# Maxima split between the score pairs, VectorE's work in smaller pieces, and expert tiles fetched at loaded addresses

### What is the reference?

```python
xn = layernorm(x)
x = x + attention(xn, w_qkv, w_out) + b_out + fp4_ffn(xn)      # gate, up, down quantized in blocks of 16
xn = layernorm(x)
x = x + attention(xn, Wq, Wk, Wv, Wo, biases) + moe(xn)

def moe(xf):                                    # E = 8 experts, K = 2, hidden width 512
    gates = softmax(relu(xf @ Wr1 + br1) @ Wr2 + br2)
    tg, ti = top_k(gates, 2); tg = softmax(tg / 2)
    out = silu(xf @ Ws1 + bs1) @ Ws2 + bs2      # shared expert
    for e in range(8):
        h = silu(xf @ We1[e] + be1[e]) @ We2[e] + be2[e]
        out = out + sum(tg * (ti == e))[:, None] * h
    return out
```

### What was edited?

- In a slot the order of pairs was scores, scores, maxima, maxima. It becomes scores, maxima, scores, maxima. A place "m" behind the first maxima is new for VectorE.
- VectorE's longer pieces (quantization, norm statistics, the split of q and k, the router) are cut into shorter ones, with the same operations, at "m" and "c"; several helpers move by a slot.
- `xsort` rows have 130 columns: the token's number and its first expert ride along. Rows are cleared by 32 DMAs that ScalarE issues in turns a and b of batch 0, not by 16 of SyncE ahead of them.
- SyncE fetches each expert tile with plain DMAs at an address that it loads into a register: one for the weights, one for the 256 rows. VectorE works out, for each tile, where its rows belong; GpSimd scatters them into `y2`, two planes in token order. The end then reads `y2` with two plain DMAs for each batch.
- The first expert tile comes in slot 6 of the last turn a, not in slot 0.

```diff
-NZERO = ROWS // (16 * P)
+XW = P + 2
+ZR = 8
+NZERO = ROWS // (ZR * P)
+PLANE = B * T + 1
+FIRST_TILE = 6
...
             # TensorE, turn a (turn b likewise)
                     work_a(b, k, "a")
+                    if b >= 1:
+                        maxima(1, b - 1, k, 0)
                     if b <= LAST:
                         score_pair(0, b, k, 1)
                     work_a(b, k, "b")
                     if b >= 1:
-                        maxima(1, b - 1, k)
+                        maxima(1, b - 1, k, 1)
                     flush_sums()
                     if b <= LAST:
                         pending.append((slot_of(0, b, k), 0, b, k))
-                    else:
-                        tile_step(k)
+                    elif k >= FIRST_TILE:
+                        tile_step(k - FIRST_TILE)
...
             # ScalarE
+            def clear_rows(i):
+                if i < NZERO:
+                    act.dma_start(xsort[i * ZR * P:(i + 1) * ZR * P, :].rearrange("(p r) c -> p (r c)", p=P),
+                                  hs[:, 0:3, :].rearrange("p c t -> p (c t)")[:, 0:ZR * XW]).then_inc(zero_out, 16)
...
             # VectorE
             def tile_in(i):
                 bank = from_ring(("T", i))
                 dve.tensor_copy(xgT[i % 2], bank[:, 0:TS]).then_inc(ring_free, 1)
+                dve.tensor_scalar(plane[i % 2][:, :], xg[i % 2][:, :, P + 1], t_exp[:, i:i + 1], float(PLANE), ALU.not_equal, ALU.mult)
+                dve.scalar_tensor_tensor(no_token[i % 2][:, :], xg[i % 2][:, :, P], 0.0, aside[:, i, :], ALU.is_equal, ALU.mult)
+                dve.drain()
+                dve.tensor_tensor(plane[i % 2][:, :], plane[i % 2][:, :], xg[i % 2][:, :, P], ALU.add)
+                dve.drain()
+                dve.tensor_tensor(y_row[:, i, :], plane[i % 2][:, :], no_token[i % 2][:, :], ALU.add).then_inc(y_row_ready, 1)
...
             def turn_a(b):
                 for k in range(SLOTS):
                     work_a(b, k, "a")
+                    if b >= 1:
+                        maxima(1, b - 1, k, 0)
+                    work_a(b, k, "m")
                     work_a(b, k, "b")
                     if b >= 1:
-                        maxima(1, b - 1, k)
+                        maxima(1, b - 1, k, 1)
                     work_a(b, k, "c")
...
             # GpSimd
-            pool.wait_ge(scattered, 16 * 8 * B)
-            pool.wait_ge(tiles_ready, 1)
             for i in range(NTILE):
-                fetch_weights(i)
-                fetch_tokens(i)
-            pool.wait_ge(tiles_ready, 2)
-            pool.wait_ge(y_out[0], 16 * ((NTILE + 1) // 2))
-            pool.wait_ge(y_out[1], 16 * (NTILE // 2))
-            for b in range(B):
-                fetch_results(b)
+                scatter_results(i)
...
+            def scatter_results(i):
+                pool.wait_ge(y_row_ready, i + 1)
+                ring_read(pool, ("TO", i))
+                for h in range(2):
+                    pool.indirect_dma_start(out=y2[:, :], out_offset=bass.IndirectOffsetOnAxis(ap=y_row[:, i, h:h + 1], axis=0),
+                                            in_=yo[i % 2][:, h * P:(h + 1) * P], in_offset=None).then_inc(y_out[i % 2], 16)
...
             # SyncE
+            def fetch_weights(i):
+                first = sp.value_load(w_row[0:1, i:i + 1], min_val=0, max_val=(E - 1) * P)
+                if i >= NW:
+                    sp.wait_ge(ring_full, ring.at(("TO", i - NW))[1] + 1)
+                sp.dma_start(wbuf[i % NW], wmoe[bass.ds(first, P), :]).then_inc(w_in[i % NW], 16)
+
+            def fetch_tokens(i):
+                first = sp.value_load(x_row[0:1, i:i + 1], min_val=0, max_val=ROWS - TS)
+                if i >= 2:
+                    sp.wait_ge(ring_full, ring.at(("T", i - 2))[1] + 1)
+                    sp.wait_ge(y_row_ready, i - 1)
+                sp.dma_start(xg[i % 2], xsort[bass.ds(first, TS), :].rearrange("(h p) c -> p h c", p=P)).then_inc(xg_in[i % 2], 16)
...
+            fetch_weights(0)
             for i in range(NTILE):
...
+                fetch_tokens(i)
+                if i + 1 < NTILE:
+                    fetch_weights(i + 1)
+            sp.wait_ge(y_out[0], 32 * ((NTILE + 1) // 2))
+            sp.wait_ge(y_out[1], 32 * (NTILE // 2))
             for b in range(B):
+                if b >= 2:
+                    sp.wait_ge(summed, b - 1)
+                for c in range(2):
+                    first = c * PLANE + 1 + b * T
+                    sp.dma_start(yb[b % 2][:, c, :, :], y2[first:first + T, :].rearrange("(t p) c -> p t c", p=P)).then_inc(yb_in[b % 2], 16)
```

More of the change, by code:

```diff
@@ L321, in ffn_down, with maxima @@
                 done.then_inc(ring_full, 1)
-            def maxima(l, b, u):
+            def maxima(l, b, u, i):
                 g, t = u // NT, u % NT
-                if t == 0:
+                if i == 0 and t == 0:
                     pe.wait_ge(max_in[l][g], (b + 1) * N_MAX)
[L328 to L333, removed]
+                bank, full = to_pair(("M", l, b, u, i))
+                for j in range(2):
+                    r = slice(32 * (2 * i + j), 32 * (2 * i + j) + 32)
+                    done = pe.matmul(bank[:, j, :], qm[l][r, g, t * P:(t + 1) * P], km[l][r, g, :], start=True, stop=True)
+                done.then_inc(full, 1)
             def max_rows(l, b, half):
@@ L518, in work_b @@
                 at = (k, place)
-                if b >= 1 and at == (0, "a"):
+                if b >= 1 and at == (1, "a"):
                     max_rows(1, b - 1, 1)
@@ L584, in turn_b @@
                     work_b(b, k, "a")
+                    if b + 1 <= LAST:
+                        maxima(0, b + 1, k, 0)
                     if b >= 1:
@@ L588, in turn_b @@
                     if b + 1 <= LAST:
-                        maxima(0, b + 1, k)
+                        maxima(0, b + 1, k, 1)
                     flush_sums()
@@ L633, in _ @@
                     max_rows(0, 0, 0)
-                maxima(0, 0, u)
+                for i in range(2):
+                    maxima(0, 0, u, i)
             pe.wait_ge(weights_in, 16 * N_WEIGHT_DMAS)
@@ L639, in _ @@
             turn_a(B)
-            for i in range(SLOTS, NTILE + 1):
-                if i == SLOTS:
+            for i in range(SLOTS - FIRST_TILE, NTILE + 1):
+                if i == SLOTS - FIRST_TILE:
                     max_rows(1, LAST, 1)
@@ L775, in work_b @@
                 at = (k, place)
-                if b >= 1 and at == (0, "a"):
+                if b >= 1 and at == (1, "a"):
                     max_rows(1, b - 1, 1)
-                if at == (1, "a"):
+                if at == (1, "b"):
                     sums_out(0, b, 1)
@@ L783, in work_b @@
                     copy_out(("aT", 0, b), attT[:, :])
-                if at == (9, "a"):
-                    if b >= 1:
-                        sums_out(1, b - 1, 0)
+                if b >= 1 and at == (9, "a"):
+                    sums_out(1, b - 1, 0)
+                if at == (9, "b"):
                     copy_out(("xT1", b), xnT[1][:, :])
@@ L818, in turn_a @@
                     work_a(b, k, "b")
-                    if b > LAST:
-                        tile_hidden(k)
+                    if b == 0:
+                        clear_rows(k)
+                    if b > LAST and k >= FIRST_TILE:
+                        tile_hidden(k - FIRST_TILE)
             def turn_b(b):
@@ L829, in turn_b @@
                     work_b(b, k, "b")
+                    if b == 0:
+                        clear_rows(SLOTS + k)
             act.wait_ge(consts_set, 1)
@@ L854, in _ @@
             turn_a(B)
-            for i in range(SLOTS, NTILE):
-                if i == SLOTS:
+            for i in range(SLOTS - FIRST_TILE, NTILE):
+                if i == SLOTS - FIRST_TILE:
                     max_rows(1, LAST, 1)
@@ L953, in quantize_x @@
                     dve.drain()
-                    quantize_scales(src, T, qsc[0])
+                    quantize_maxima(src, T)
                 if step == 1:
-                    wait(dve, h_ready, 2 * b)
-                    quantize_binades(dst, src, T).then_inc(xq_scaled, 1)
+                    quantize_scales(T, qsc[0])
+                if step == 2:
+                    quantize_scaled(dst, src, T)
+                if step == 3:
+                    quantize_binades(dst, T).then_inc(xq_scaled, 1)
             def quantize_h(b, i, step):
@@ L962, in quantize_h @@
                     wait(dve, xq_ready, b + 1)
-                    wait(dve, h_ready, 2 * b + i - 1)
+                    wait(dve, h_ready, 2 * b + i)
                     dve.drain()
-                    quantize_scales(h, 2 * F0, qsc[i])
+                    quantize_maxima(h, 2 * F0)
                 if step == 1:
-                    wait(dve, h_ready, 2 * b + i)
-                    quantize_binades(h, h, 2 * F0).then_inc(h_scaled, 1)
+                    quantize_scales(2 * F0, qsc[i])
+                if step == 2:
```

(64 more changed lines are left out.)

241 lines of the change are left out of this document (117 added, 124 removed).

### Where does the old version spend its time?

The page is one execution under the profiler, slowest core; times in us unless marked ns, Lnnn a source line. Parts: engine busy times, 40 slices in busy tenths (PEclk is TensorE's granted clock), DMA queues, the critical chain, the costliest instruction groups (busy, mean ns, idle before and its releaser), DMA issues.

```text
span 1619.1 us, 18732 instructions
## 1 busy us (share of the span) xinstructions
PE 1174.5 (73%) x6739; PEld 514.3 (32%) x6807; DVE 958.4 (59%) x1492; ACT 774.4 (48%) x979; POOL 477.9 (30%) x467
## 2 busy tenths in 40 slices
PE   2667578867886788678867986698789468888841
PEld 1113123312331233123312421243124156677510
DVE  7755776767676767676767666766763335311122
ACT  1044164646474547464746474657466423233540
POOL 6041214131313031313131313121131334355475
PEclk9768688989898889898989898989889889999985
DMA  5944252144214421441144114411410464355332
GB/s 136 344 176 111 84 126 69 31 113 110 62 31 115 108 62 31 118 119 48 31 114 123 48 31 122 113 49 25 136 28 1 130 151 130 113 162 172 100 104 70
DMA packets 143230, 159.64 MB, mean 99 GB/s; under 512 B 14586, under 2 KB 132547, under 8 KB 141091
## 3 DMA queue, kind: packets, MB, share of 16 engines
q1 hardware_dynamic: 129986, 123.87, 27.6%
q0 software_dynamic: 12208, 34.04, 7.0%
q10 hardware_dynamic: 944, 0.54, 0.1%
HBM read 90.11 MB, written 67.76 MB: 98 GB/s over the span
## 4 chain that ended last, share of the span: by engine, by line
PE 39%; DVE 23%; ACT 12%; POOL 9%; issue 7%; DVEq 5%; DMA 5%; SPq 0%; ACTq 0%; POOLq 0%
DVE nm L987 12%; PE sums L351 8%; PE mx L363 8%; ACT ex L701 6%; PE mx L332 4%; PE ring L462 3%; PE ring L261 2%; PE ring L437 2%; PE ring L256 2%; DMA ks<-xsort,x_idx 2%; PE mx L453 2%; POOL qs L1419 2%; DVEq L964 2%; PE ring L266 2%; ACT L701 1%
## 5 line engine op out<-in xcount | busy, mean ns | idle before, releaser
L987 DVE TENSOR_REDUCE nm<-mx 128x2 f32<-128x1024 f32 x512 | 601.3, 1217 | 193.9 <-PE mx L332 192.2
L701 ACT ACTIVATE ex<-mx 128x1024 f32<-128x1024 f32 x512 | 514.1, 1024 | 358.8 <-PE mx L363 357.1
L363 PE MATMUL mx<-qs,ks 74*128 74x512 bf16 (+1 forms) x956 | 307.7, 411 | 87.5 <-DVE nm L987 56.1
L351 PE MATMUL sums<-ex,vs 128*18 128x512 f32 x2048 | 295.4, 651 | 5.1 <-ACT pv_sb L705 3.4
L332 PE MATMUL mx<-km,qm 32*128 32x512 bf16 x1024 | 146.0, 426 | 71.3 <-DVE nm L987 48.1
L363 PEld LDWEIGHTS mx<-qs,ks 128*128 128x128 bf16 (+1 forms) x1024 | 77.3, 101 | 366.1 <-issue 167.3
L1370 POOL TENSOR_TENSOR parts<-qk_f,parts 128x512 bf16<-128x512 f32 x32 | 37.2, 1182 | 438.6 <-DVE parts L903 438.6
L1379 POOL TENSOR_TENSOR h_sb<-h_sb,binade 128x704 f32<-128x704 f32 x32 | 53.5, 1670 | 189.8 <-DVE binade L934 188.6
L332 PEld LDWEIGHTS mx<-km,qm 32*128 32x128 bf16 x1024 | 35.1, 93 | 228.1 <-DVE nm L987 92.2
L1343 POOL TENSOR_TENSOR rstd<-veps,minus_half 128x4 f32<-128x4 f32 x16 | 16.6, 1035 | 251.0 <-DVE veps L890 250.9
L1398 POOL DMA_INDIRECT xsort<-xn,pos_i x64 | 62.5, 977 | 35.4 <-DVE pos_i L1071 18.3
(11 more groups left out here) (209 smaller groups left out, 1663.7 us busy)
## 6 DMA issues: line engine op xcount, KB each, us to landing
scratch<-parts SPq DMA_DIRECT2D x128, 256.0 KB, 3.5
ks<-scratch SPq DMA_DIRECT2D x64, 256.0 KB
qs<-scratch SPq DMA_DIRECT2D x64, 256.0 KB
xsort<-hs SPq DMA_DIRECT2D x16, 1024.0 KB, 23.3
qm<-scratch SPq DMA_DIRECT2D x64, 128.0 KB, 2.6
km<-scratch SPq DMA_DIRECT2D x64, 128.0 KB, 2.6
rest<-parts SPq DMA_DIRECT2D x32, 128.0 KB, 3.3
ysort<-qs SPq DMA_DIRECT2D x20, 128.0 KB, 1.8
```

The lines of the kernel that those rows point to most:

```text
L351: done = pe.matmul(acc[32 * j:32 * j + 2 * VW, :], values[:, start:start + 2 * VW], ex[:, s % NEX, j, :], start=q == 0 and t == 0, stop=q ...
L363: done = pe.matmul(bank[:, j, :], ks[l][r, h, t * P:(t + 1) * P], qs[l][r, h, :], start=True, stop=True)
L701: act.activation(ex[:, s % NEX, 2 * i:2 * i + 2, :], bank[:, :, :], ACT.Exp, scale=SCALE).then_inc(free, 1)
L987: dve.tensor_reduce(nm[l][:, t, h:h + 2], bank[:, :, :], AX.X, ALU.max, negate=True).then_inc(free, 1)
```

### What were the times without the change?

| what | value |
|---|---|
| time, 3 runs | 1619.58, 1624.69, 1626.31 us |
| profiled execution | 1621.52 us, span 1619.1 us |
| busy in the span | TensorE 1174.5 us (73%), VectorE 958.4 (59%), ScalarE 774.4 (48%), GpSimd 477.9 (30%) |
| `nm` maxima, L987 | 512 of 1217 ns |
| exponentials, L701 | 512 of 1024 ns |
| token fetches from `xsort`, L1411 | 944 ns of GpSimd each (`qs` half of them) |
| clearing of `xsort`, by SyncE | 16 DMAs of 1024 KB, 23.3 us from issue to landing |

### What happened to the run time?

The edit saved 6.2% of the run time.

The kernel after took 1523.35 us (median of 4 runs, 1519.04 to 1524.82), the kernel before 1625.43 us beside it. The ratio is 0.9375, with a 95% interval of 0.9346 to 0.9404: 102 us less.

A forecast was written before the change was run, and what follows sets the result against it. No engine was taken as full in the turns; GpSimd's issues were taken to hold the expert tiles and end. Savings of 25 + 16 + 16 + 33 = 90 us gave 1535 us, range 1490 to 1585 us.

The forecast's parts named there:

- the turns: Between first scores and last scatter: alternating pairs and shorter VectorE pieces save some 25 us over the 1120 us of turns.
- the end: After the last expert tile: plain reads replace GpSimd's issues, 35 to 40 us where 74 us passed, about 33 us less.
- the start: Before the first scores: moving the clearing off SyncE's queue changes little.
- the wait for the first tile: Between last scatter and first expert tile: plain DMAs land that tile some 8 us sooner.
- the tiles: In the 39 expert tiles: fetches without GpSimd save 0.4 us each, 16 us; at most about 0.85 us each.
- the freeing of buffers in turn: In the turns: alternating scores and maxima has a different engine free each of three buffers; part of the 25 us.
- the feared waits of 0.7 us in every slot: Rival in the turns: TensorE waits for the other engine in 256 slots, 180 us, about 1740 us; slower chance 0.03.
- the six slots of maxima: At the expert stage's beginning: maxima fill the wait for the first tile, worth about 8 us.

### Why was the prediction right, and where it was wrong?

**The time.** 1535 us was forecast and 1523.35 us came: 90 us less were forecast and 102 came. That the sum is so near is partly luck. By the stages of the profiled runs the turns gave 24 us more than forecast, the end 5 and the start 6 more, but the wait for the first tile and the tiles fell short by 15 and 14 us. The gain comes from two stages: the turns (48.9 us), by VectorE's shorter pieces and GpSimd's earlier normalization, and the end (38.1 us), by 16 plain reads in place of 64 issues of GpSimd.

**The end, right.** The forecast was that GpSimd's issues set the end and that plain reads would take 33 us away. The end shrank from 95.8 to 57.7 us. With only the reads put back on GpSimd as 64 indirect DMAs, the end was 96.6 us long again and the kernel took 1563.09 us. Each issue held GpSimd for 0.94 us, with 0.3 us between two, 81 us in all. The Trainium skill ("Perfetto Trace Analysis", section "DMA Optimizations") advises that, where descriptor generation is what binds, spreading the DMAs over the engines that can issue them may help; the trace agrees, with GpSimd 2.71 us busy at the end after and ScalarE's exponentials, 33.65 us busy in 57.7, on the chain in its place. Here the reads also became fewer and larger, 16 plain ones for 64 indirect ones, and how much each of the two gave was not run.

**The turns, right in direction, too small in size and half right in cause.** The forecast gave 25 us to two things together: the order scores, maxima, scores, maxima, by which each buffer is freed by another engine in turn, and the shorter VectorE pieces, which hold the maxima back less; 48.9 us came. The step that failed is the freeing of buffers in turn: with the alternation alone undone the kernel took 1523.34 us, against 1523.35, and with the alternation alone in the kernel before it took 1620.96 us, against 1623.98. So the feared waits of 0.7 us in every slot did not come either. **What gave the turns their time is two other parts.** One is the second half of that step, the shorter pieces of VectorE at their new places: with the long pieces back the kernel took 1554.17 us, 29 us more. The other was left out of the forecast's sum altogether: GpSimd now normalizes layer 0's batch after next before it rounds the hidden values. TensorE had waited 28.7 us in five waits for that normalization; with the old order back the kernel took 1549.88 us, 27 us more, and with the new order alone in the kernel before, 1603.8 us, 24 us less. The two parts together in the kernel before gave 1550.83 us and turns of 1116.1 us, against 1187.4 before and 1138.5 after.

Why pieces that do the same work matter: VectorE was busy only 687 us of the 1006 us between the first and the last scatter with the long pieces, yet the maxima that TensorE waits for stand behind whatever piece is ahead of them in VectorE's program. With the long pieces the addition and the norm statistics ran from 916.74 to 919.09 us with no maximum between them, and three maxima followed. The Trainium skill ("Perfetto Trace Analysis", section "Tensor Engine Instruction (MATMUL, LD_WEIGHTS)") says of VectorE, ScalarE and GpSimd that they are strict first in, first out; the trace agrees, as TensorE sat idle for 1.48 us there until a maximum was done. But added waiting is the smaller part of the price. From the first scatter to the last TensorE was idle 4.4 us longer than in the kernel after and busy 21.0 us longer with the same matmuls, at a granted clock of 0.93 of full speed against 0.95; one stretch with the same 41 matmuls took 11.8 us at 0.71 and 8.8 us at 1.00. This is read from the profiles, and what exactly made the clock fall there is not shown: in the kernel after TensorE also idled 1.05 and 1.49 us near that place and kept the full clock. How much of the 29 us is the cutting and how much the new places was not run either; most pieces come up to a slot earlier or later, and the second half of the hidden values begins four slots later.

**The first expert tile, wrong.** The forecast was 8 us sooner by plain DMAs; it came 6.6 us later, 26.7 us after the last scatter's issue against 20.1. The step that failed is the unsaid one that SyncE's queue is free at that time. SyncE was still issuing the last attention's stores and sixteen loads, about 0.55 us of queue each, until 1244.2 us, while the last scatter had been issued at 1228.8. The first product stands behind the rows of the second tile: their last fetch was issued 20.4 us after the last scatter and landed in 5.82 us, where before it was issued 10.6 us after it and landed in 8.91. So the landing did become shorter, and the later issue cost more than that. Moving those loads back made the stretch 22.9 us, still above 20.1, since SyncE then waited for a store behind VectorE's work; and the loads delayed the tiles that followed, so that the kernel took 1529.95 us, 6 us more.

**The tiles, the term mis-sized.** 16 us were forecast for the 39 tiles from faster fetches, 0.4 us each, and 8 from the six slots of maxima put ahead of them; together they measured 9.8 us. The maxima did move: 12 of them ran while the first tile was awaited, against 1 before. A tile without maxima beside it took 4.91 us before (23 in 112.9 us) and 4.71 after (29 in 136.7), 0.2 us less and not 0.4; with maxima beside it 6.7 us (16 in 106.6) and 7.3 (10 in 73.0). TensorE was busy 83% of the part without maxima before and 85% after. GpSimd's three fetches a tile went, and two scatters of results came; the waits for rows stayed: a tile's rows still follow its weights in one queue, and the chain after still has landings of 4.14 to 4.55 us from `xsort` every few tiles.

**The start.** The forecast had it change little, with the clearing moved off SyncE's queue; it became 6 us shorter.

**What stays open.** The rest of the change costs some 20 us of the turns, 1138.5 against 1116.1 us. The alternation is not all of it: with the pairs together again, as in the kernel with the two parts alone, the turns still took 1144.7 us. The clearing can hold little of it: its DMAs were issued by 180 us, and ahead of the first scatter at 248.1 us the turns took 157.8 us against 152.0. The alternation and the helpers' places each made no difference to the kernel's time alone; both undone together was not tried, nor were the wider rows of `xsort`.

### What carries over to other kernels?

When several engines share a stage and none is full, follow the chain to the piece that holds the others up, and ask of each engine what stands ahead of the work that somebody waits for: moving one independent piece ahead of a dependent one on GpSimd gave 24 us, cutting and spreading VectorE's pieces 29 us, and a finer interleaving of scores and maxima nothing. When a stage grows, compare busy and idle time of its main engine at either end: the same instructions can have become longer because the granted clock fell. Before moving transfers to another engine's queue, read what that queue issues at the time, since its older issues and their waits come first. Read every hunk of a diff, the short one that only reorders calls too.

### What did the runs show that was not expected?

- Two parts of the change alone made the turns 22 us shorter than the whole change did (1116.1 against 1138.5 us, one profiled run each).
- Busy time of TensorE is no measure of work done. With the alternation the 1024 matmuls of the maxima covered 209.9 us, and 146.0 before, at nearly the same 422 and 426 ns each: fewer of them overlap when they come two at a time and not four.
- The granted clock did not follow TensorE's busy share. From the first scatter to the last it was 0.91 of full speed (2.4 GHz) before, with TensorE busy 808.32 of 1033.3 us, and 0.95 after, with 837.78 of 980.7; but it was 0.91 too with the alternation alone (868.13 of 1029.0) and 0.94 with the two parts alone (794.19 of 964.1).
- Each DMA that SyncE issued for the attention's stacks took about 0.5 to 0.6 us of its queue, so sixteen of them delayed a fetch by 9 us (1234.8 to 1244.2 us).
